# Causal masks of attention scores as TensorE tiles of 64 rows by 64 columns instead of 64 by 128

## The edit

Each mask matmul writes only the 64 partitions of its half of the bank instead of all 128, and its weights are the 64 by 64 identity in the first half of `pick` instead of a 64 by 128 block whose other 64 columns are zero. Moving operands, order, count and semaphores stay.

```diff
                 def hide(bank, at, diagonal, masks, part, last):

                     half, cols, mask = part
-                    out = bank[:, :].rearrange("p (c t) -> p c t", t=P)[:, diagonal, cols]
+                    out = bank[half * TILE:(half + 1) * TILE, :].rearrange("p (c t) -> p c t", t=P)[:, diagonal, cols]
                     mask = masks[at:at + TILE, mask].unsqueeze(1).broadcast_to([TILE, out.shape[1], out.shape[2]])
-                    return pe.matmul(out, sh.pick[at:at + TILE, half, :], mask, start=False, stop=last, skip_group_check=True)
+                    return pe.matmul(out, sh.pick[at:at + TILE, 0, 0:TILE], mask, start=False, stop=last, skip_group_check=True)
```

## The program it belongs to

```python
def _causal_attn(q, k, v):
    scale = 1.0 / math.sqrt(q.shape[-1])
    scores = jnp.einsum('bthd,bshd->bhts', q, k) * scale
    t = q.shape[1]
    mask = jnp.tril(jnp.ones((t, t), dtype=bool))
    scores = jnp.where(mask, scores, -jnp.inf)
    attn = jax.nn.softmax(scores, axis=-1)
    return jnp.einsum('bhts,bshd->bthd', attn, v)
...
ctx = _causal_attn(q, k, v)
...
q2 = conv_out.transpose(0, 2, 1).reshape(b, s, NUM_HEADS, HEAD_DIM)
ctx2 = _causal_attn(q2, k, v)
```

## Where the time went without the edit

| | before |
|---|---|
| time, median of 3 runs | 1580.57 us (1580.33 to 1586.63) |
| profiled execution: its own time, and its span | 1579.11 us, 1577.4 us |
| TensorE busy | 1390.3 us (88%) |
| VectorE busy | 980.6 us (62%) |
| ScalarE busy | 773.2 us (49%) |
| mask matmuls, `later` and `earlier` | 1280 of each: 203.0 and 196.5 us |
| score matmuls, lines 763 and 776 | 1024 of each: 313.3 and 304.4 us |
| exponentials, line 670 | 640, 347.3 us, 597 ns each |
| maxima, line 696 | 640, 407.0 us, 678 ns each |

### Profiler output for the unedited kernel

The page is one execution under the profiler, slowest core; times in us unless marked ns, Lnnn a source line. Parts: engine busy times, 40 slices in busy tenths (PEclk is TensorE's granted clock), DMA queues, the critical chain, the costliest instruction groups (busy, mean ns, idle before and its releaser), DMA issues. The chain is left out here.

```text
span 1577.4 us, 31544 instructions
## 1 busy us (share of the span) xinstructions
PE 1390.3 (88%) x10596; PEld 1027.4 (65%) x10596; DVE 980.6 (62%) x1883; ACT 773.2 (49%) x1279; POOL 198.0 (13%) x216
## 2 busy tenths in 40 slices
PE   5969999999598999999944779999699999689998
PEld 4756666665376656666524658888587778568886
DVE  5757787787124777787526855665666666554444
ACT  2324676677321576776712235555435353345554
POOL 4100000000121000000025420000132221200000
PEclk9986999999798799999957869999899999789999
DMA  8995667674376566666433100000000000000000
GB/s 286 377 379 123 161 152 161 151 155 130 111 287 218 123 154 158 156 155 160 106 122 112 53 27 1 1 0 1 4 0 1 1 0 1 1 9 19 27 27 27
DMA packets 103077, 163.06 MB, mean 103 GB/s; under 512 B 10785, under 2 KB 53409, under 8 KB 101729
## 3 DMA queue, kind: packets, MB, share of 16 engines
q1 hardware_dynamic: 102112, 161.28, 35.5%
q0 software_dynamic: 896, 0.92, 0.3%
HBM read 94.01 MB, written 67.63 MB: 102 GB/s over the span
## 5 line engine op out<-in xcount | busy, mean ns | idle before, releaser
L670 ACT ACTIVATE attn_probs<-bank 128x512 f32<-128x512 f32 x640 | 347.3, 597 | 212.5 <-PE bank L756 210.4
L696 DVE TENSOR_REDUCE attn_block_max<-bank 128x4 f32<-128x512 f32 x640 | 407.0, 678 | 59.6 <-PE bank L756 59.3
L1358 PE MATMUL bank<-xt_sb,ffn_w 128*128 128x512 f32 (+1 forms) x1536 | 374.0, 404 | 5.1 <-POOL ffn_w L1242 5.1
L1358 PEld LDWEIGHTS bank<-xt_sb,ffn_w 128*128 128x128 f32 x1536 | 293.3, 192 | 75.7 <-POOL ffn_w L1242 5.3
L763 PE MATMUL bank<-k,q 48*128 48x512 f32 (+3 forms) x1024 | 313.3, 400 | 18.2 <-PEq L276 11.9
L776 PE MATMUL bank<-q,k 49*128 49x512 f32 (+3 forms) x1024 | 304.4, 373 | 16.5 <-ACT attn_probs L670 14.8
L1302 DVE TENSOR_TENSOR ffn_acc<-ffn_acc,ffn_relu 128x512 f32<-128x512 f32 x224 | 154.2, 691 | 178.8 <-ACT ffn_relu L1264 178.8
L1264 ACT ACTIVATE ffn_relu<-bank,ffn_bias_e,ffn_share 128x512 f32<-128x512 f32 x224 | 174.6, 779 | 151.2 <-PE bank L1358 151.2
L776 PEld LDWEIGHTS bank<-q,k 49*128 49x128 f32 x1024 | 164.7, 193 | 77.1 <-ACT attn_probs L670 58.8
L756 PE MATMUL bank<-later,pick 64*128 64x128 bf16 (+2 forms) x1280 | 203.0, 243 | 0.0
L756 PE MATMUL bank<-earlier,pick 64*128 64x128 bf16 (+2 forms) x1280 | 196.5, 238 | 0.0
(11 more groups left out here) (147 smaller groups left out, 1526.4 us busy)
## 6 DMA issues: line engine op xcount, KB each, us to landing
k<-k_parts SPq DMA_DIRECT2D x128, 192.0 KB, 3.6
q<-q_parts SPq DMA_DIRECT2D x128, 192.0 KB, 4.2
attn_v<-v_ones SPq DMA_DIRECT2D x64, 256.0 KB, 3.7
weighed<-attn_raw SPq DMA_DIRECT2D x64, 256.0 KB, 2.0
q_parts<-qkv_out_parts SPq DMA_DIRECT2D x16, 512.0 KB, 6.0
k_parts<-qkv_out_parts SPq DMA_DIRECT2D x16, 512.0 KB, 5.4
v_ones<-qkv_v SPq DMA_DIRECT2D x8, 1024.0 KB, 7.4
q_parts<-conv_out_parts SPq DMA_DIRECT2D x16, 512.0 KB, 3.5
```

The source lines that it names most:

```text
L670: act.activation(probs[r % 2][:, u, :], exp_bank[bank_of(u)][:, :], ACT.Exp, scale=SCALE).then_inc(s_exp_read, 1)
L696: dve.tensor_reduce(out, blocks, AX.X, ALU.max).then_inc(s_max_read, 1)
L1358: mm = pe.matmul(unit_bank[u % 4][:, :], wp[wi][:, k, e, m * P:(m + 1) * P], sh.xt[:, xi, k, bass.ds(S * b, S)], start=(i == 0 and k == 0) ...
```

## A guess before measuring

TensorE was taken to bound the attention stages. Two shape changes at 0.23 us a step, less 0.06 or 0.03 us, left some 0.19 us, times ten steps and 64 groups 120 us: 1700 us predicted, between 1630 and 1765.

## Measured

The kernel now needs 29.0% more time.

| | before | after |
|---|---|---|
| time, median of 4 runs | 1583.45 us (1580.33 to 1586.63) | 2042.86 us (2041.10 to 2046.16) |
| ratio | | 1.290 (95% interval 1.286 to 1.294) |
| span of the profiled execution | 1577.4 us | 2039.4 us |
| mean granted clock of TensorE | 0.926 | 0.703 |

What follows compares the result with a forecast made beforehand.

Steps and rivals of the forecast that it cites:

- TensorE sets the pace in the attention stages, and few waits for ScalarE can absorb an added time: Both attention stages: TensorE busy 106.88 of 110 us at full clock, so nearly all it loses or gains is on the path.
- The narrow masks of a bank stream side by side: Masks of each bank, as 64 by 64 tiles: the shorter one costs nothing, saving 0.48 us a group.
- Two shape changes cost 0.23 us a step, less the gain some 0.19 us, 120 us in all: Every step, to column tiles and back from 48 by 128 scores: the net cost over ten steps and 64 groups.
- the gain: Masks of a bank streaming side by side: 0.06 us saved in six steps of a group, 0.03 us in four.
- The clock: Both attention stages: TensorE taken at full clock, as between 240 and 350 us; no cost given for a lower clock.
- The rival, near 1550 us: Masks: 64-row tiles of 128 and 64 columns mix without a gap, 64 groups save 0.48 us each; chance of faster 0.17.

## Review

### Why the prediction was wrong

The main cause: the changes of tile shape empty TensorE at two places of every step, and with those gaps the chip granted TensorE half its clock, 0.50, through both attention stages. The kernel before started each stage at 0.50 too and then had 1.00; the changed kernel stayed at 0.50 in both. A group of four heads went from 8.5 to 15.9 us. With only the second mask of each bank narrow, which has the same two shape changes a step, a group took 10.2 us in a stretch at 1.00 and 16.9 us in one at 0.50, within one run. So of the 459 us, by an estimate from that kernel, some 106 us (1.65 us a group over 64 groups) are the shape changes at full clock, and the rest, about 350 us, is the clock.

Point by point:

- **TensorE sets the pace in the attention stages, and few waits for ScalarE can absorb an added time.** The first half is right: TensorE was busy 106.88 of 110 us before, and the wait of ScalarE for its banks rose from 210.4 to 610.5 us after. The second half is not right everywhere. With narrow masks in two of the ten steps, one of the two steps took 0.87 us as before, because TensorE waited for ScalarE there in any case.
- **The narrow masks of a bank stream side by side.** Right. Four of them start within 0.01 us, where the second of a bank came 0.13 us after the first at the same clock of 0.50. What this gained was not measured by itself.
- **Two shape changes cost 0.23 us a step, less the gain some 0.19 us, 120 us in all.** About right in size, at full clock, and if anything too high. With only the second mask of each bank narrow, a group at 1.00 took 1.65 us more than before, 0.17 us a step or 106 us in all, without the gain and net of what waits took up. In one step with all four masks narrow, at full clock and with nothing to wait for, it was 0.13 us: 0.57 us instead of 0.44. At a clock of 0.50 it was 0.20 us: 0.97 us instead of 0.77. The term was read from the gaps round the weighing with the values, where the kernel before changed shape. The Trainium skill, TensorEngine Tiling (Array Packing), Key Properties, states that a change of tiling mode, and not of the tile alone, drains TensorE; the traces agree, with the first narrow mask 0.40 us after the start of its scores where a wide one came after 0.34 us, both at full clock.
- **The clock.** This is the step that failed. The prediction read "at full clock" off one stretch of before and carried it into the sum: every term was priced at 1.00, and 1765 us was the top of the range. The kernel after ran both stages at 0.50, which cost about 350 us. The prediction had no term for what its own gaps would do to the clock.
- **The rival, near 1550 us,** needed tiles of 128 and of 64 columns to mix without a gap. They do not: at full clock the next scores came 0.16 us after the last narrow mask and 0.03 us after a wide one.

That it is the emptying which brings the clock down, and not the column tiles, is borne out from both sides. With wide masks only, no shape change, and TensorE made to wait for its own last matmul at the same two places, the clock stood at 0.50 to 0.55 in the first attention and the kernel took 2313.32 us. Its gaps were longer than those of the shape changes, 0.57 us to the masks instead of 0.40. And with the narrow masks kept but every score matmul issued twice, so that more columns lay between the gaps, the clock rose to 1.00 for a part of the run, and a group then took 12.1 us, less than the 15.9 us of the changed kernel, which has half of those score columns. With narrow masks in two of ten steps the clock was 1.00 between 240 and 350 us.

The Trainium skill, TensorE: Matmul & The Clock Gate, What's actually happening, says that the gate sets the clock by how busy TensorE has been lately. The profile's busy time does not bear this out: it was 110.00 of 110 us in the changed kernel at 0.50, and 106.88 of 110 us in the kernel before at 1.00. A record of the profile runs on until the last column has left the array, and so it covers the gaps.

What stays open: two kernels sat near the edge. With the second mask alone narrow, one run stayed at 0.50 for about 100 us of the first attention and for about 200 us of the second before it had the full clock (1810.08 us), and another took 1755.47 us; with every score matmul twice, the runs took 2128.27 and 1912.15 us. What decides in such a kernel when the clock rises was not tried. Nor is it known why the kernel with narrow masks in two of ten steps lost 20 us when its groups at full clock lost only some 4 to 5 us together. A kernel with all score matmuls as 64-column tiles too, which would need no shape change in a step, was not run.

### What to carry to other kernels

Price a change of tile shape as an emptying of TensorE, from a place where the trace already has one, and count both ways, in and out. Then ask whether a step that is emptied so often will keep the full clock: here some 0.17 us a step of added time would have cost about 106 us, and with the clock that the gaps took from the other matmuls of the stages they cost 459 us. Zero columns in a mask that keep the shape of its neighbours are cheap beside that: the kernel that has them took 1583.45 us, the one without them 2042.86 us.

### What the runs showed of the hardware that had not been expected

- The granted clock answers to gaps that no busy share shows. TensorE was busy 110.00 of 110 us by its records at a granted clock of 0.50, and 106.88 of 110 us at 1.00 in the kernel before. Idle time of the weight loads put down to "issue" was the visible trace of it: 223.1 us ahead of the loads for `earlier`, 1.5 us before.
- More work could make groups shorter. With the narrow masks and twice the score columns a group took 12.1 us where the clock was 1.00; with the score columns once it took 15.9 us at 0.50.
- Gaps in two of ten steps left the clock at 1.00 in the stretch from 240 to 350 us; with them in all ten steps, in the changed kernel, the same stretch stood at 0.50.
- The same instructions can run at 0.50 for a long time and then at 1.00: with the second mask alone narrow, the first attention left 0.50 after about 100 us, at about 210 us of the span, and the second one after about 200 us, at about 800 us. A group took 16.9 us at the one clock and 10.2 us at the other.
